# Memory attention taken by pairs of sequences, with the tail's buffers placed anew

## Time and profile before

| | |
|---|---|
| median of 3 runs | 1641.72 us |
| profiled execution, its time | 1640.33 us |
| its span | 1638.5 us |
| PE busy | 1379.3 us (84%) |
| DVE busy | 1166.6 us (71%) |
| ACT busy | 650.7 us (40%) |
| POOL busy | 243.4 us (15%) |
| mean granted TensorE clock | 0.915 of full |

### The profile page before, as it was taken

The page is one execution under the profiler, slowest core; times in us unless marked ns, Lnnn a source line. Parts: engine busy times, 40 slices in busy tenths (PEclk is TensorE's granted clock), DMA queues, the critical chain, the costliest instruction groups (busy, mean ns, idle before and its releaser), DMA issues. The chain is left out here.

```text
span 1638.5 us, 17767 instructions
## 1 busy us (share of the span) xinstructions
PE 1379.3 (84%) x6346; PEld 1046.6 (64%) x6346; DVE 1166.6 (71%) x1510; ACT 650.7 (40%) x1002; POOL 243.4 (15%) x111
## 2 busy tenths in 40 slices
PE   7415889889999999999899899899966797576678
PEld 3312445567889878788798798787865754333345
DVE  6976666665987977969969879779687375353343
ACT  2114565434462643643625526436343414231111
POOL 0940000211112012012120120120121200010000
PEclk9657899799999999999999999999989899788889
DMA  6000000221001010010010110101120402235500
GB/s 249 1 0 0 23 23 22 87 101 31 20 29 59 10 49 28 17 46 23 19 58 9 40 46 9 49 28 46 44 96 19 193 0 79 89 101 161 158 31 12
DMA packets 23263, 86.28 MB, mean 53 GB/s; under 512 B 1912, under 2 KB 2024, under 8 KB 21240
## 3 DMA queue, kind: packets, MB, share of 16 engines
q1 hardware_dynamic: 23216, 85.66, 15.7%
HBM read 79.69 MB, written 5.96 MB: 52 GB/s over the span
## 5 line engine op out<-in xcount | busy, mean ns | idle before, releaser
L1210 PE MATMUL PS<-Ph,ctxn_high 125*128 125x448 f32 x384 | 150.2, 391 | 40.7 <-DVE Pl L1866 40.0
L778 ACT ACTIVATE sqx<-PS 125x512 f32<-125x512 f32 x192 | 109.7, 598 | 168.2 <-DVE kss L1821 97.2
L596 POOL TENSOR_TENSOR ctxn_low<-ctxn_raw,ctxn_high 125x768 fp32r<-125x768 f32 x32 | 73.1, 2285 | 587.8 <-ACT ctxn_high L771 587.8
L1210 PE MATMUL PS<-wkh,ctxT_high 128*125 128x512 f32 x384 | 154.2, 402 | 3.8 <-ACT sqx L778 2.6
L1211 PE MATMUL PS<-wkl,ctxT_high 128*125 128x512 f32 x384 | 152.6, 397 | 0.0
L1212 PE MATMUL PS<-wkh,ctxT_low 128*125 128x512 f32 x384 | 152.5, 397 | 0.0
L1210 PE MATMUL PS<-Qph,ctxT_high 128*125 128x448 f32 x384 | 143.8, 374 | 3.4 <-DVE Sx L1912 3.4
L1212 PE MATMUL PS<-Ph,ctxn_low 125*128 125x448 f32 x384 | 145.0, 378 | 0.0
L1211 PE MATMUL PS<-Pl,ctxn_high 125*128 125x448 f32 x384 | 144.9, 377 | 0.0
L1212 PE MATMUL PS<-Qph,ctxT_low 128*125 128x448 f32 x384 | 141.7, 369 | 0.0
L1211 PE MATMUL PS<-Qpl,ctxT_high 128*125 128x448 f32 x384 | 141.4, 368 | 0.0
(11 more groups left out here) (310 smaller groups left out, 2684.1 us busy)
## 6 DMA issues: line engine op xcount, KB each, us to landing
ctxT_raw<-in_ctxT SPq DMA_DIRECT2D x32, 375.0 KB, 2.9
ctxn_raw<-in_ctxn SPq DMA_DIRECT2D x32, 375.0 KB
e_ctxT<-in_ctxT SPq DMA_DIRECT2D x8, 1500.0 KB, 23.3
e_ctxn<-in_ctxn SPq DMA_DIRECT2D x8, 1500.0 KB
wproj_raw<-in_wproj SPq DMA_DIRECT2D x2, 2048.0 KB, 11.2
qx_d<-qxTi SPq DMA_DIRECT2D x4, 896.0 KB, 4.1
qxb<-qx_d SPq DMA_DIRECT2D x8, 448.0 KB, 6.2
wx_q<-in_wx_q SPq DMA_DIRECT2D x1, 2048.0 KB, 12.7
```

The lines of the kernel that those rows point to most:

```text
L778: act.activation(sqx[:, k, :], PS[0:TP, 2 * (t % 2) + k, :], ACT.Square)\
L1210: pe.matmul(out, high, rhs_high, start=start, stop=False)
```

```diff
-        tail = ExitStack()
-        se = place(tail)
-        y = se("y", [PAIR, NP, C]); yT = se("yT", [P, CT, TOK])
...
-        sp_("gap", [P, 128])
+        sp_("gap", [P, 2048])
...
-        memory = ExitStack()
-        sy = place(memory)
-        e_ctxn = sy("e_ctxn", [TP, 2, NCH, CH, C]); e_ctxT = sy("e_ctxT", [P, 2, NCH, CT, CH * TP])
-        masku = sy("masku", [TP, B, TT], U8); maskf = sy("maskf", [TP, B, TT])
...
-        mcount = sy("mcount", [TP, B]); valid = sy("valid", [P, B])
-        late = ExitStack()
-        sl = place(late)
-        e_q = sl("e_q", [P, 2, CT, N])
...
-        e_S = sl("e_S", [N, 2, NCH, CH * TP])
...
-        late.close()
+        outputs.close()
...
+        tail = ExitStack()
+        se = place(tail)
+        y = se("y", [PAIR, NP, C]); yT = se("yT", [P, CT, TOK])
+        mask8 = se("mask8", [P, NP, SC], U8)
+        mask_add = se("mask_add", [P, SC]); mask_count = se("mask_count", [P, NP])
+        unset = se("unset", [P, 1])
+        e_q = se("e_q", [P, CT, B, ROWS])
+        e_ctxT = [se("e_ctxT0", [P, 2, NCH, CT, CH * TP])]
+        e_ctxn = [se("e_ctxn0", [TP, 2, NCH, CH, C])]
         moe = ExitStack()
         sm = place(moe)
+        wug = sm("wug", [P, CT, 2 * INTER]); wd1 = sm("wd1", [P, IT, C])
...
+        late = ExitStack()
+        sl = place(late)
+        e_S = sl("e_S", [P, 2, SC])
+        e_PT = sl("e_PT", [TP, TT, P]); e_max = sl("e_max", [P, 2]); e_Z = sl("e_Z", [P, NP])
+        e_r = sl("e_r", [P, NP]); e_O = sl("e_O", [P, NP, C])
+        h2 = sl("h2", [P, IT, TOK])
+        late.close()
...
+        second = ExitStack()
+        s2 = place(second)
+        e_ctxT.append(s2("e_ctxT1", [P, 2, NCH, CT, CH * TP]))
+        e_ctxn.append(s2("e_ctxn1", [TP, 2, NCH, CH, C]))
+        second.close()
...
         sg = place(weights)
+        sg("ahead", [P, 4480])
...
+            sp.wait_ge(S["p_used"], NH)
+            for s in range(2):
+                sp.dma_start(mask8[s * ROWS:(s + 1) * ROWS].rearrange("p i t -> p (i t)"),
+                             a["mask_rows"][s].partition_broadcast(ROWS)).then_inc(S["ld_mask"], 16)
+            def memory_loads(j):
+                if j == 1:
+                    sp.wait_ge(S["d_out_ps"], E + 1)
+                if j >= 2:
+                    sp.wait_ge(S["e_scores"], j - 1)
                 for s in range(2):
...
+                    sp.dma_start(e_ctxT[j % 2][:, s], a["ctxT"][2 * j + s].rearrange("c p k t -> p c k t"))\
+                      .then_inc(S[f"ld_e_ctxT{j % 2}"], 16)
+                if j >= 2:
+                    sp.wait_ge(S["e_pv"], j - 1)
+                for s in range(2):
+                    for rows_of in (slice(0, EVEN), slice(EVEN, TP)):
+                        sp.dma_start(e_ctxn[j % 2][rows_of, s], a["ctxn"][2 * j + s].rearrange("c p t k -> p c t k")[rows_of])\
+                          .then_inc(S[f"ld_e_ctxn{j % 2}"], 16)
+            for j in range(NP):
+                memory_loads(j)
             sp.wait_ge(S["out_ready"], 2)
             sp.dma_start(out, y[:]).then_inc(S["stored"], 16)
             sp.wait_ge(S["stored"], 16)
...
+            pool.wait_ge(S["p_used"], NH)
+            pool.memset(unset[:], -1e30)
+            pool.memset(e_q[:, :, :, N:ROWS], 0.0).then_inc(S["e_cleared"], 1)
...
@@ -969,46 +961,38 @@
                 act.wait_ge(S["h_inv_ps"], f + 1)
                 act.copy(vT1[:, f, :], PS[:, f, 0:TOK]).then_inc(S["h_inv"], 1)
+            def additive_mask(j):
+                wait(act, "e_masked", j)
+                act.activation(mask_add[:], mask8[:, j, :], ACT.Identity, bias=unset[:], scale=1e30)\
+                   .then_inc(S["e_mask_add"], 1)
+            act.wait_ge(S["ld_mask"], 32)
+            act.wait_ge(S["e_cleared"], 1)
+            additive_mask(0)
             act_rsqrt(act, link, "e_ln", PAIR, NP)
...
+            for h in range(CT):
+                act.wait_ge(S["turned"], CT * TURNS.index("e") + h + 1)
+                act.copy(e_q[:, h, :, 0:N], PS[:, h, 0:TOK].rearrange("p (b n) -> p b n", n=N))\
+                   .then_inc(S["kept"], 1)
+            def memory_exp(j):
+                act.wait_ge(S["e_max"], j + 1)
+                act.activation(e_S[:, j % 2], e_S[:, j % 2], ACT.Exp, bias=e_max[:, j % 2:j % 2 + 1],
+                               accum_out=e_Z[:, j:j + 1]).then_inc(S["e_exp"], 1)
+            def keep_turned_exps(j):
+                for q in range(3):
+                    act.wait_ge(S["e_pT_ps"], 3 * j + q + 1)
+                    wait(act, "e_pv", j)
+                    act.copy(e_PT[:, 4 * q:4 * q + 4, :], PS[0:TP, 4 + q, :].rearrange("p (t n) -> p t n", n=P))\
                        .then_inc(S["e_pT"], 1)
...
+            for j in range(NP):
+                memory_exp(j)
+                if j + 1 < NP:
+                    additive_mask(j + 1)
+                keep_turned_exps(j)
             act_rsqrt(act, link, "f_ln", PAIR, NP)
...
@@ -1487,65 +1471,50 @@
             pe_turn_rows(pe, "e", y)
             pe.wait_ge(S["kept"], CT * (TURNS.index("e") + 1))
...
+            def memory_scores(j):
+                pe.wait_ge(S[f"ld_e_ctxT{j % 2}"], 32 * (j // 2 + 1))
+                wait(pe, "e_masked", j)
                 for c in range(NCH):
...
                     for h in range(CT):
...
+                        for s in range(2):
+                            last = pe.matmul(PS[s * ROWS:(s + 1) * ROWS, c, 0:CH * TP], e_q[:, h, 2 * j + s, :],
+                                             e_ctxT[j % 2][:, s, c, h, :], start=(h == 0), stop=(h == CT - 1))
                 last.then_inc(S["e_scores"], 1)
...
+            def turn_exps(j):
+                pe.wait_ge(S["e_exp"], j + 1)
+                wait(pe, "e_pT", 3 * j)
+                for q in range(3):
+                    for t in range(4 * q, 4 * q + 4):
+                        last = pe.transpose(PS[0:TP, 4 + q, (t % 4) * P:(t % 4 + 1) * P],
+                                            e_S[:, j % 2, t * TP:(t + 1) * TP], ident)
                     last.then_inc(S["e_pT_ps"], 1)
...
+            def memory_readout(j):
+                pe.wait_ge(S[f"ld_e_ctxn{j % 2}"], 64 * (j // 2 + 1))
+                wait(pe, "e_O", j)
                 for t in range(TT):
...
+                    if t % 4 == 0:
+                        pe.wait_ge(S["e_pT"], 3 * j + t // 4 + 1)
+                    for s in range(2):
+                        last = pe.matmul(PS[s * ROWS:(s + 1) * ROWS, 7, 0:C], e_PT[:, t, s * ROWS:(s + 1) * ROWS],
+                                         e_ctxn[j % 2][:, s, t // CH, t % CH, :], start=(t == 0), stop=(t == TT - 1))
                 last.then_inc(S["e_pv"], 1)
...
+            memory_scores(0)
+            for j in range(NP):
+                if j + 1 < NP:
+                    memory_scores(j + 1)
+                turn_exps(j)
+                memory_readout(j)
+            pe.wait_ge(S["e_O"], NP)
             for i in range(NP):
...
+                last = pe.matmul(PS[0:PAIR, 2 + i // 2, (i % 2) * C:(i % 2) * C + C], const("place"), e_O[:, i, :],
+                                 start=True, stop=True)
                 if i % 2:
                     last.then_inc(S["rows_ps"], 1)
...
@@ -2064,13 +2033,12 @@
             def count_mask():
                 dve.wait_ge(S["ld_mask"], 32)
...
+                link(dve.tensor_reduce(mask_count[:], mask8[:], AX.X, ALU.add))
+                link(dve.tensor_scalar(mask_count[:], mask_count[:], 0.5, None, ALU.is_gt))
             last = dve_layernorm(dve, link, "h_ln", x3, y)
             last.then_inc(S["rows_ready"], 1)
...
             for i in range(NP):
                 dve.wait_ge(S["h_qk"], i + 1)
                 link(dve.tensor_tensor(sq1[:, i, :], qk1[:, i, :], qk1[:, i, :], ALU.mult))
@@ -2103,51 +2071,38 @@
             last = dve_layernorm(dve, link, "e_ln", x4, y)
             last.then_inc(S["rows_ready"], 1)
...
+            count_mask()
+            def mask_scores(j):
+                s = j % 2
+                dve.wait_ge(S["e_scores"], j + 1)
+                dve.wait_ge(S["e_mask_add"], j + 1)
+                wait(dve, "e_pT_ps", 3 * (j - 1))
+                dve.scalar_tensor_tensor(
+                    e_S[:, s].rearrange("n (c k) -> n c k", c=NCH), PS[:, 0:NCH, 0:CH * TP], 1.0 / float(np.sqrt(C)),
+                    mask_add[:].rearrange("n (c k) -> n c k", c=NCH), ALU.mult, ALU.add).then_inc(S["e_masked"], 1)
+                dve.wait_ge(S["e_masked"], j + 1)
+                link(dve.tensor_reduce(e_max[:, s:s + 1], e_S[:, s], AX.X, ALU.max))
                 dve.tensor_scalar(e_max[:, s:s + 1], e_max[:, s:s + 1], -1.0, None, ALU.mult).then_inc(S["e_max"], 1)
...
+            def inverse_exps(j):
+                dve.wait_ge(S["e_exp"], j + 1)
+                link(dve.reciprocal(e_r[:, j:j + 1], e_Z[:, j:j + 1]))
+                link(dve.tensor_scalar(e_r[:, j:j + 1], e_r[:, j:j + 1], mask_count[:, j:j + 1], None, ALU.mult))
```

(135 more changed lines are left out.)

## The result

The changed kernel takes 1563.62 us, the median of 4 runs (1560.43 to 1566.68), against 1640.93 us; the ratio is 0.9527, with a 95% interval of 0.9499 to 0.9555. That is 77 us fewer, where 42 us were forecast.

A forecast was written before the change was run, and what follows sets the result against it. TensorE's work and the loads were taken to alternate over about 150 us; four pairs at 23 us (92 us) plus 5, 2, 6 and 3 us gave 108 us, 42 us fewer: 1600 us, between 1582 and 1616 us.

The forecast's parts named there:

- the step that failed: Memory attention stage: TensorE keeps its products per sequence; a pair costs 10.4 + 10.7 us plus about 2 us for turns, 23 us.
- the sum: Memory attention stage: four pairs at 92 us plus 5, 2, 6 and 3 us make 108 us in place of 150 us.
- The 5 us for slow first scores: Start of the memory attention stage: 5 us added to the four pairs' 92 us because the first scores run slowly.
- 92 us: Memory attention stage: TensorE's scores, readouts and turns for four pairs at 23 us each.
- the overlap as a way to be faster: TensorE in the memory attention: if the two halves of a pair overlap, the kernel is faster than forecast; no size given.
- the load behind which others stand: Context loads: the turned one waits behind a plain one costing some 14 of 20.51 us, more than twice the turned one.
- 26 us were forecast: Context loads of a slot: four transfers of about 6.5 us, the 112-row ones about as fast as the turned ones.
- The late load of pair 3: Memory attention stage: 6 us added for a load of pair 3 that still comes late.
- The other side: Whole stage with TensorE at the slow pace: 180 us and a time of 1670 us; chance of slower 0.02.
- the slow pace of TensorE: Whole memory attention stage: 10 us for scores and as much for the readout of a sequence.

## Why the direction was right and the size wrong

**Main cause.** The stage was bound by loads and by TensorE in turn, and the change sped up both: TensorE's busy time in it fell from 114.1 to 55.5 us, its idle time from 35.3 to 17.8 us. Of the 77 us, 39 hang on two parts: the plain context in 112 and 13 rows, and the two sequences of a pair side by side on TensorE. With both undone the kernel took 1602.8 us; with the transfers in one piece alone 1589.9 us, 26 us above the changed kernel's 1563.6; with the two sequences one after the other alone 1586.6 us, 23 us above it. The transfer is the larger of the two: put into the kernel before by itself, it took the time from 1640.6 to 1605.6 us. That the gain was 77 us and not 42 is in the main the other one, the two sequences side by side, which the forecast didn't have.

**Wrong: the step that failed.** "TensorE keeps its products per sequence ... A pair then costs 10.4 + 10.7 us, and about 2 us for turns": the sum took the products of the two sequences to run one after the other, 23 us a pair. They overlap. A pair's readout took 5.35 us, scores 5.23 to 7.50 us and turns 1.50 us, together about 14 us. With the two sequences taken apart the readout took 9.70 us, the scores 9.1 to 10.8 us and the turns 1.51 us, 22 us a pair, and the kernel 1586.6 us, inside the range that was given. So 23 of the 36 us by which the kernel was faster than the 1600 us forecast are this step. The rest lies in smaller terms: with the sequences apart the stage took 96.7 us, still 11 us below the 108 us of the sum. The 5 us for slow first scores didn't come on top (10.5 us, where 10.4 us were put down for any pair), and scores, readouts and turns of the four pairs took 86.6 us in place of 92 us. The prediction named the overlap as a way to be faster and gave it no price. The count of products showed nothing, since it stayed the same; what pointed to it is that the two products of a pair write partitions 0 to 63 and 64 to 127 and don't need each other. The Trainium skill, TensorEngine Tiling (Array Packing), section Theoretical Speedup, gives up to twice the speed where a dimension of a product is at most 64; here it is the 64 columns of the stationary side. The readout agrees: 9.70 / 5.35 = 1.81.

**Half right: the load behind which others stand.** The prediction said that the turned context wasn't slow itself but stood behind a plain one of the same size that took more than twice as long. The runs bear this out: in one piece the plain loads ran at 127 GB/s and a DMA share of 0.33, about 5 engines of 16, the turned ones at 390 GB/s and 1.01. It also said that transfers of 112 rows would run about as fast as the turned one. They didn't: in 112 and 13 rows the plain loads kept all engines busy, with a share of 1.04, but ran at 224 GB/s. That a slot's four transfers took 27 us in the trace, from the first issue at 1454.4 us to the landing at 1481.4 us, where 26 us were forecast, is therefore partly luck. At these rates two plain loads take 13.7 us and two turned ones 7.9 us, an estimate; the rest is the start of the transfers and the next plain loads, issued from 1466.3 us on, which ran in between. Cut into 115 and 10 rows the kernel took 1589.2 us, as with one piece, so the count of transfers isn't the cause. The Trainium skill, DMA: Bandwidth & Descriptors, section Why a DMA increments its semaphore by 16 and not by 1, says that a transfer is spread over the largest number of engines up to 16 that divides the slowest dimension of both its sides; by that rule 125 and 115 rows get 5 engines, 112 get 16 and 13 get 13. The measured shares of 0.33 (125 rows) and 0.32 (115 rows) agree with 5 of 16; no run shows 13 rows by themselves.

**The late load of pair 3.** I had put down 6 us of TensorE idle, and the chain shows a wait of 24.35 us, of which TensorE sat idle for 15 us. That follows from the overlap: the transfers took 27 us, about what was forecast, but the products that were to hide them took 14 us a pair in place of 23. With the sequences apart the idle time was 7.1 us, near the 6.

**The other side did not come.** A way to a slower kernel was named as well, and it asked for the slow pace of TensorE throughout. The granted clock was 0.70 to 0.79 in the scores that come after waits, between its two levels of 0.50 and 1.00, and 1.00 in the readouts.

**What the early start gave.** With all context loads held back to 1375 us, about where they began before, the kernel took 1565.0 us: nothing lost. The slots' size is another matter. Before, two sequences lay ready and six were loaded inside the stage; now four lie ready. With the two main parts undone the kernel was still 37 us faster than before. The two sequences fewer, 6,000 KB, take 39 us at the 159 GB/s that the loads kept up in the stage before, an estimate. But of the 38 us by which the stage of that run was shorter, 27 are busy time of TensorE (86.8 us in place of 114.1 us), so the shorter steps of a pair seem to have a part too. No run changed the slots alone, and how the 37 us divide stays open.

## What to carry to other kernels

When a wait names one load, ask what stands ahead of it in the queue, and read the DMA share: a steady 0.3 with loads waiting meant here a transfer that kept only a third of the engines busy, and another split of its rows mended it. Read the GB/s beside it: a share of 1 stood beside 224 GB/s and beside 390 GB/s. Where a product fills only half of the output's partitions, put an independent one for the other half right behind it; the order of issue alone was worth a factor of 1.8 on the readout here. When two resources bound a stage in turn, price the change of each with the other as it will be after the change, since time saved on one uncovers the other.

## What the runs showed of the hardware that I had not expected

- Two fp32 products into partitions 0 to 63 and 64 to 127 overlap when they alternate: 48 products of a readout took 5.35 us alternating and 9.70 us one half after the other; at a granted clock of 1.00 the 32 products of a pair's scores took 5.23 to 5.28 us alternating and 9.12 us otherwise.
- Three rows decide: 112 + 13 rows gave 1563.6 us, 115 + 10 rows 1589.2 us, with the same bytes and the same count of transfers.
- A full DMA share is not one rate: at 1.04 the loads of 112 + 13 rows ran at 224 GB/s, at 1.01 those of 128 rows at 390 GB/s.
- The turns of a pair, 12 of 128 by 125, took 1.50 us, and 12 of 56 by 125 had taken 1.44 us, so turning twice the data cost nothing.
- A little was given back behind the stage: the last 64 products of the kernel took 15.77 us at a granted clock of 0.89, between its two levels, where they had taken 14.08 us at 1.00. Why the clock was lower there, no run shows.
